# Second layer of a four-layer graph network: weights one step later in double buffers, updates two steps later, half of the moments taken in the first layer

### What is the reference?

```python
def _layernorm(x, axis=-1, eps=1e-05):
    m = jnp.mean(x, axis=axis, keepdims=True)
    v = jnp.var(x, axis=axis, keepdims=True)
    return (x - m) / jnp.sqrt(v + eps)

# first layer
q, k, v = h @ Wq.T, h @ Wk.T, h @ Wv.T
rel = adj.T * (q @ k.T);  rel = rel / norm(rel, axis=2)
x = x + rel @ v

# second layer, F = 256, ALPHA = 0.2
h = h @ W
s1, s2 = h @ a[:F], h @ a[F:]
e = leaky_relu(s1[:, :, None] + s2[:, None, :], ALPHA) * adj
att = softmax(e, axis=2)
x = x + elu(att @ h + beta * h)

# third layer: x + norm_adj @ (h @ weight) + bias
# fourth layer: x + eight-head attention, mask adj, with biases
```

### Which lines change?

Attention weights of the second layer are turned and applied three steps after their product instead of two, the elu exponential four steps after it instead of three, and the update of x six instead of four; scores, exponentials, weights, negated maxima and sums have two buffers. VectorE's step has a new order: the update first, then mask, the reciprocal of the pair before, leaky, the weights of the pair before, maximum, then statistics. The statistics of even pairs are taken in the first layer's odd steps (`moments_even`), four pairs to one inverse root on GpSimd (`root_even`); those of odd pairs are spread over two steps (`moments_odd`). GpSimd waits in each step for VectorE's weights before its addition and its centring, which now comes after the addition. VectorE's first-layer loop is unrolled. In the diff, buffer and semaphore declarations, the wider `mhalf` and the renamed buffer in `turn_prob` are cut.

```diff
...
@@ -75,10 +80,10 @@
         tT = sb("tT", [128, C, 2, N])
         valb = [sb(f"val{b}", [128, 2, D + 2]) for b in range(4)]
         val = valb[0]
-        leaky_e = sb("leaky_e", [128, 2, N])
+        leaky_b = [sb(f"leaky_e{b}", [128, 2, N]) for b in range(2)]
         masked_e = sb("masked_e", [128, 2, N])
-        exp_e = sb("exp_e", [128, 2, N])
-        att = sb("att", [128, 2, N])
+        exp_b = [sb(f"exp_e{b}", [128, 2, N]) for b in range(2)]
+        att_b = [sb(f"att{b}", [128, 2, N]) for b in range(2)]
         attT = sb("attT", [128, 2, N])
         exp_u = [sb(f"exp_u{b}", [128, 2, D]) for b in range(2)]
         neg_u = sb("neg_u", [128, 2, D])
@@ -226,6 +232,66 @@
                 ins = nc.gpsimd.tensor_scalar(xnb[b][:, g, :], x_of(p, g), nmean[:, b, g:g + 1],
                                               rstd[:, b, g:g + 1], ALU.add, ALU.mult)
             ins.then_inc(xn_ready, 1)
+
+        def root_even(pool, q):
+
+            pool.wait_ge(l1_even_stats, q + 1)
+            part = slice(8 * q, 8 * q + 8)
+            nc.gpsimd.tensor_tensor(rstd_even[:, part], vare_even[:, part], mhalf[:, :], ALU.pow).then_inc(l1_even_root, 1)
+
+        def root_odd(pool, p):
+
+            inverse_root(pool, p // 2, l1_stats_ready, l1_rstd_ready, (p // 2) % 2)
+
+        def centre_first(pool, p, turned, freed):
+
+            if p % 2:
+                b = (p // 2) % 2
+                pool.wait_ge(l1_rstd_ready, p // 2 + 1)
+                scalars = [(nmean[:, b, g:g + 1], rstd[:, b, g:g + 1]) for g in range(2)]
+            else:
+                pool.wait_ge(l1_even_root, p // 8 + 1)
+                scalars = [(nmean_even[:, p + g:p + g + 1], rstd_even[:, p + g:p + g + 1]) for g in range(2)]
+            pool.wait_ge(turned, freed)
+            for g in range(2):
+                ins = nc.gpsimd.tensor_scalar(xnb[p % 2][:, g, :], x_of(p, g), *scalars[g], ALU.add, ALU.mult)
+            ins.then_inc(l1_xn_ready, 1)
+
+        def moments_even(dve, k):
+
+            dve.wait_ge(l0_x_done, 2 * k + 1)
+            if k > 0:
+                dve.wait_ge(l1_even_step, 2 * k)
+            for g in range(2):
+                ins = nc.vector.bn_stats(stats_even[:, g, :], x_of(2 * k, g))
+            ins.then_inc(l1_even_step, 1)
+            dve.wait_ge(l1_even_step, 2 * k + 1)
+            for g in range(2):
+                ins = nc.vector.bn_aggr(mv_even[:, k, g, :], stats_even[:, g, :])
+            ins.then_inc(l1_even_step, 1)
+            if k % 4 == 3:
+                q, pairs = k // 4, slice(k - 3, k + 1)
+                dve.wait_ge(l1_even_step, 2 * k + 2)
+                mean, var = (mv_even[:, pairs, :, i].rearrange("p k g -> p (k g)") for i in range(2))
+                part = slice(8 * q, 8 * q + 8)
+                nc.vector.scalar_tensor_tensor(nmean_even[:, part], mean, -2.0, mean, ALU.mult, ALU.add)
+                nc.vector.scalar_tensor_tensor(vare_even[:, part], var, EPS, var, ALU.add, ALU.max).then_inc(l1_even_stats, 1)
+
+        def moments_odd(dve, i, g):
+
+            b = i % 2
+            if g == 0 and i < 2:
+                dve.wait_ge(l0_xn_ready, PAIRS - 1 + i)
+            elif g == 0:
+                dve.wait_ge(l1_xn_ready, 2 * i - 2)
+            ins = nc.vector.bn_stats(stats[:, b, g, :], x_of(2 * i + 1, g))
+            if g == 1:
+                ins.then_inc(l1_step, 1)
+                dve.wait_ge(l1_step, 2 * i + 1)
+                for g in range(2):
+                    ins = nc.vector.bn_aggr(mv[:, b, g, :], stats[:, b, g, :])
+                ins.then_inc(l1_step, 1)
+                root_argument(dve, i, l1_step, l1_stats_ready, b)
 
         def gather_nodes(pe, ps, p, src, xn_ready):
 
@@ -513,12 +579,15 @@
 
                 for p in range(1, PAIRS - 2):
                     step(p, p % 2)
+                    if p % 8 == 1 and p > 1:
+                        root_even(pool, p // 8 - 1)
                 for n in range(2):
-                    inverse_root(pool, n, l1_stats_ready, l1_rstd_ready, n)
                     inverse_norm(PAIRS - 3 + n)
-                    pool.wait_ge(tr_done, PAIRS - 1 + n)
-                    centre(pool, n, n, l1_rstd_ready, l1_xn_ready)
+                    if n % 2:
+                        root_odd(pool, n)
+                    centre_first(pool, n, tr_done, PAIRS - 1 + n)
                 inverse_norm(PAIRS - 1)
+                root_even(pool, PAIRS // 8 - 1)
 
             @block.vector
             def _(dve):
@@ -644,9 +713,12 @@
                         constants()
                     if p > 1:
                         weight_low(p - 2)
-                with dve.Fori(3, PAIRS // 2 - 2) as j:
-                    step(2 * j + 1, 1)
-                    step(2 * j + 2, 0)
+                    if p % 2:
+                        moments_even(dve, p // 2)
+                for p in range(7, PAIRS - 3):
+                    step(p, p % 2)
+                    if p % 2:
+                        moments_even(dve, p // 2)
                 for n, p in enumerate(range(PAIRS - 3, PAIRS)):
                     if p + 1 < PAIRS:
                         low_part(p + 1, (p + 1) % 2)
@@ -654,12 +726,13 @@
                     mask(p, p % 2)
                     update(p - 1)
                     low_v(p)
-                    if n < 2:
-                        dve.wait_ge(xn_ready, p + 2)
-                        layer_norm_stats(dve, n, l1_step, l1_stats_ready, n)
+                    if n != 1:
+                        moments_even(dve, p // 2)
+                    else:
+                        moments_odd(dve, 0, 0)
+                        moments_odd(dve, 0, 1)
                 relation_low(PAIRS - 1)
-                dve.wait_ge(l1_xn_ready, 1)
-                layer_norm_stats(dve, 2, l1_step, l1_stats_ready)
+                moments_odd(dve, 1, 0)
                 update(PAIRS - 1)
 
 
@@ -674,7 +747,7 @@
             l1_pt_ready, l1_x_done, l1_att_done = pt_ready, x_done, att_done
             stats_ready, rstd_ready = l1_stats_ready, l1_rstd_ready
             HT, HG, PT, EE, UU = bank[0], banks[:, 1:3, :], bank[3], bank[4], bank[5:8]
-            nmax, rsum, rinv = small[:, 0:2], small[:, 2:4], small[:, 4:6]
+            nmax_b, rsum_b, rinv = [small[:, 0:2], small[:, 8:10]], [small[:, 2:4], small[:, 6:8]], small[:, 4:6]
 
             def attend(p):
                 nc.tensor.wait_ge(l1_pt_ready, p + 1)
@@ -713,15 +786,15 @@
 
                 def step(p):
                     product(p)
-                    if p >= 2:
-                        turn_prob(p - 2)
+                    if p >= 3:
+                        turn_prob(p - 3)
                     if p + 1 < PAIRS:
                         turn(p + 1)
                     else:
                         gather_nodes(pe, HT, 0, xn, l2_xn_ready).then_inc(l2_yt_done, 1)
                     spread(p)
-                    if p >= 2:
-                        attend(p - 2)
+                    if p >= 3:
+                        attend(p - 3)
 
                 pe.wait_ge(l0_x_done, PAIRS)
                 pe.wait_ge(consts_ready, 1)
@@ -730,8 +803,9 @@
                     step(p)
                 pe.wait_ge(val_ready, PAIRS)
                 gather_nodes(pe, bank[1], 1, xn2, l2_xn_ready).then_inc(l2_yt_done, 1)
-                turn_prob(PAIRS - 2)
-                attend(PAIRS - 2)
+                for p in (PAIRS - 3, PAIRS - 2):
+                    turn_prob(p)
+                    attend(p)
                 turn_prob(PAIRS - 1)
 
             @block.scalar
@@ -752,10 +826,10 @@
 
                 def softmax_exp(p):
                     act.wait_ge(nmax_ready, p + 1)
-                    act.wait_ge(prob_ready, since(p))
-                    for g in range(2):
-                        ins = nc.scalar.activation(exp_e[:, g, :], leaky_e[:, g, :], ACT.Exp, bias=nmax[:, g:g + 1],
-                                                   accum_out=rsum[:, g:g + 1])
+                    act.wait_ge(prob_ready, since(p - 1))
+                    for g in range(2):
+                        ins = nc.scalar.activation(exp_b[p % 2][:, g, :], leaky_b[p % 2][:, g, :], ACT.Exp,
+                                                   bias=nmax_b[p % 2][:, g:g + 1], accum_out=rsum_b[p % 2][:, g:g + 1])
                     ins.then_inc(exp_ready, 1)
 
                 def elu_negative(p):
@@ -771,27 +845,30 @@
 
                 def step(p):
                     copy_h(p)
-                    if p >= 2:
-                        copy_pT(p - 2)
+                    if p >= 3:
+                        copy_pT(p - 3)
                     if p + 1 < PAIRS:
                         copy_hT(p + 1)
                     if p >= PAIRS - 2:
                         q = p + 2 - PAIRS
                         act.wait_ge(tr_done, PAIRS - 1 + q)
                         relu_norm(act, q, q, xnb[q], l2_shift_ready).then_inc(l2_xn_ready, 1)
-                    if p >= 3:
```

(110 more changed lines are left out.)

### Where does the old version spend its time?

One profiled execution on the slowest core, in us unless ns is written; L12 is line 12 of the kernel. 1 busy time (PEld: TensorE's weight loads), 2 busy tenths in 40 slices (PEclk: granted clock), 3 DMA queues, 4 the chain that ended last, 5 costly groups with the idle time before them and its releaser, 6 DMA issues.

```text
span 748.7 us, 22968 instructions
## 1 busy us (share of the span) xinstructions
PE 705.6 (94%) x6938; PEld 653.9 (87%) x6938; DVE 626.1 (84%) x2648; ACT 566.9 (76%) x1900; POOL 473.3 (63%) x610
## 2 busy tenths in 40 slices
PE   6999999998999999779998999999999999999995
PEld 5999999997777777679998899999999999999984
DVE  5888778776899999879998888888888888888863
ACT  3665655654777787747664999999999999999985
POOL 2445445445578778478884766667666676667652
PEclk9999999999999999989999999999999999999999
DMA  7222300000000000000000000000000000000001
GB/s 235 94 84 92 98 0 0 0 0 1 1 1 2 1 2 1 0 1 0 0 0 1 17 16 29 28 28 22 20 28 28 28 15 28 28 28 28 14 29 44
DMA packets 21683, 20.16 MB, mean 27 GB/s; under 512 B 2432, under 2 KB 21632, under 8 KB 21632
## 3 DMA queue, kind: packets, MB, share of 16 engines
q1 hardware_dynamic: 19440, 18.16, 7.6%
q10 hardware_dynamic: 2192, 1.44, 0.7%
HBM read 11.21 MB, written 8.39 MB: 26 GB/s over the span
## 4 chain that ended last, share of the span: by engine, by line
PE 76%; DVE 16%; issue 3%; ACT 2%; POOL 1%; DMA 1%; DVEq 0%; POOLq 0%; ACTq 0%
PE bank L255 42%; PE bank L1076 8%; PE bank L1068 5%; PE bank L1086 4%; PE bank L325 4%; PE bank L154 4%; PE bank L235 3%; PE bank L335 3%; DVE stats L117 3%; DVE xs L856 2%; DVE masked_e L832 2%; DVE leaky_e L837 2%; DVE att L850 2%; DVE small L840 2%; PE bank L245 1%
## 5 line engine op out<-in xcount | busy, mean ns | idle before, releaser
L1146 ACT ACTIVATE prob<-wide,small 128x128 f32<-128x128 f32 x512 | 199.1, 395 | 19.8 <-DVE small L1233 19.8
L1198 POOL TENSOR_TENSOR prob<-prob,small 128x512 f32<-128x512 f32 x128 | 133.3, 1042 | 108.1 <-DVE small L1247 108.1
L143 POOL TENSOR_TENSOR rstd<-vare,mhalf 128x2 f32<-128x2 f32 x128 | 88.8, 694 | 60.0 <-DVE vare L132 60.0
L1233 DVE CUSTOM_DVE_ANT_0 wide<-bank,mbias 128x128 f32<-128x128 f32 x512 | 116.1, 283 | 10.0 <-PE bank L1068 10.0
L226 POOL TENSOR_SCALAR xn<-xs,nmean,rstd 128x256 f32<-128x256 f32 x184 | 101.3, 561 | 11.2 <-POOL rstd L143 10.6
L117 DVE BATCH_NORM_STATS2 stats<-xs 128x6 f32<-128x256 f32 (+1 forms) x256 | 95.5, 415 | 5.7 <-DMA xs<-in_x_dram 4.5
L1146 ACT ACTIVATION_READ_ACCUMULATOR prob<-wide,small 128x1 f32 x512 | 98.3, 192 | 0.0
L1153 ACT COPY probT<-bank 128x512 f32<-128x512 f32 x128 | 72.0, 588 | 6.2 <-PE bank L1076 1.3
L1076 PE MATMUL bank<-ident,prob 128*128 128x128 f32 x512 | 73.9, 276 | 2.3 <-POOL prob L1198 2.3
L492 POOL TENSOR_TENSOR rnorm<-norm,mhalf 128x2 f32<-128x2 f32 x32 | 22.1, 690 | 79.3 <-ACT relsq L433 79.3
L1076 PEld LDWEIGHTS bank<-ident,prob 128*128 128x128 f32 x512 | 57.0, 140 | 9.6 <-issue 5.9
(11 more groups left out here) (141 smaller groups left out, 1823.6 us busy)
## 6 DMA issues: line engine op xcount, KB each, us to landing
out_dram<-xs SPq DMA_DIRECT2D x32, 256.0 KB, 2.1
xs<-in_x_dram SPq DMA_DIRECT2D x29, 256.0 KB, 2.7
xs<-in_x_dram ACTq DMA_DIRECT2D x1, 512.0 KB, 7.4
xs<-in_x_dram ACTq DMA_DIRECT2D x1, 256.0 KB, 3.7
wq<-in_L_gnn_Wq_dram SPq DMA_DIRECT2D x1, 256.0 KB, 3.3
wk<-in_L_gnn_Wk_dram ACTq DMA_DIRECT2D x1, 256.0 KB, 4.6
wv<-in_L_gnn_Wv_dram SPq DMA_DIRECT2D x1, 256.0 KB, 5.9
w<-in_L_gnn_W_dram SPq DMA_DIRECT2D x1, 256.0 KB, 7.2
```

The source lines that it names most:

```text
L143: nc.gpsimd.tensor_tensor(rstd[:, b, :], vare[:, b, :], mhalf[:, :], ALU.pow).then_inc(rstd_ready, 1)
L1146: ins = nc.scalar.activation(prob[:, r, i, :], wide[:, r, i, :], ACT.Exp, bias=nmax[r][:, i:i + 1], scale=-1.0, accum_out=rsum[r][:, i:i + 1])
L1198: nc.gpsimd.tensor_tensor(prob[:, r, :, :], prob[:, r, :, :], rinv[r].unsqueeze(2).to_broadcast([128, QUAD, N]), ALU.mult).then_inc(prob_r ...
L1233: nc.vector.tensor_tensor_reduce(out=wide[:, r, i, :], in0=SS[r][:, i * N:(i + 1) * N], in1=mbias[:, :], scale=-1.0, scalar=3e38, op0=ALU. ...
```

### How long did it take before?

| what | value |
|---|---|
| median of 3 runs | 752.18 us |
| profiled execution, its own time | 750.46 us |
| its span in the trace | 748.7 us |
| busy share of the span: TensorE, VectorE, ScalarE, GpSimd | 94%, 84%, 76%, 63% |
| granted TensorE clock, mean | 0.993 |
| first layer, 120 to 150 us: TensorE and VectorE busy | 30.00 and 23.48 us of 30 |
| VectorE, one pair of the second layer: statistics (both graphs) | 0.74 us |
| ... aggregation (both graphs), mean and variance arguments | 0.25 us, 0.16 us, 0.16 us |
| ... mask, leaky, maximum | 0.60, 0.44, 0.42 us |
| ... reciprocal, weights, update of x | 0.16, 0.61, 0.68 us |
| GpSimd, one pair: inverse root, centring, addition | 0.70, 1.10, 1.44 us |
| end of the first layer, VectorE: last low relation part, statistics, last update start at | 177.20, 177.53, 178.83 us |
| drain: last exponential of the scores, last update of x, first output product of the third layer start at | 313.06, 322.31, 326.94 us |

### What happened to the run time?

The edit hardly moved the run time (-0.39%).

The changed kernel takes 749.16 us, the median of 8 runs (747.29 to 751.46), against 752.3 us before (8 runs, 751.04 to 754.15): 0.9961 of the time, 95% interval 0.9946 to 0.9975. The profiled execution took 751.46 us, the slowest of the eight, at a mean granted clock of 0.982; the fastest had 0.993. So the two spans (749.4 us after, 748.7 before) are not compared; what follows compares stages up to the third layer.

What follows compares the result with a forecast made beforehand. TensorE's own loop was taken to bound the second layer at 3.83 us a step: -7.6 us there, +1.2, +0.3 and +1.5 given back, sum -4.6, from 752.2 to about 747.5 us; range 743.5 to 751.0.

Steps and rivals of the forecast that it cites:

- TensorE's loop becomes the limit, at 3.83 us a step: Second layer: product, ScalarE's copy, spread, attend, product sets the new pace; 28 steps take 107.2 us, the layer's change is -7.6.
- VectorE gets under this pace because half of the moments leave it (about 3.3 us): Second layer: moments leave VectorE for every second pair, 0.65 us a pair, so that it needs some 3.3 us.
- the filled gaps: Second layer, VectorE: other work put between mask, leaky and maximum, counted within the 3.3 us without a size of its own.
- The moments of pair 30 cost 1.2 us at the change of layer: End of first layer: these moments stand ahead of the last low relation part, which ran straight into the last outputs; +1.2 us.
- The first layer hardly sees the others, +0.3: First layer: 1.3 us of moments every second step delay the low part 0.45 us, which TensorE hardly sees; +0.3 us.
- The drain costs 1.5 more: End of second layer: its drain holds one attend and two updates more; +1.5 us.

### Why was the prediction right in its sum and wrong in several of its steps?

The forecast was 747.5 us (743.5 to 751.0) and faster; the changed kernel took 749.16 us, 0.9961 of 752.3 us (interval 0.9946 to 0.9975), so it gained 3.1 us where 4.6 were forecast.

**Main cause of the gain.** The second layer's step fell from 4.05 to 3.83 us, which is worth 7.50 us from product 1 to product 31. It comes from VectorE's new order in a deeper pipeline, together with GpSimd's wait for VectorE's weights; the moved moments were not needed for it. With the new order and depth but every pair's moments left in the second layer, the step was 3.83 us and the kernel took 745.31 us beside 751.57 before. With depth and buffers but VectorE's old order (and GpSimd timed as before) the step was 4.07 us and the time 750.76 us beside 751.7. In these traces a VectorE operation that reads its neighbour's result starts after that ends (0.03 to 0.04 us behind the leaky operation and the reciprocal), while one that doesn't overlaps it by about 0.09 us. Alternating the operations of two pairs saves 0.27 us a step at these two places and costs 0.03 at another; the step differs by 0.24. That depth is what makes two pairs available is read from the code: the new order was not run at the old depth.

**Main cause of what was given back.** Beside the new order, the moments taken in the first layer gained nothing and cost about half of the possible win: without them the kernel took 0.9912 of the time before (interval 0.9877 to 0.9947), with them 0.9961. On VectorE those of pair 30 stand ahead of the last low relation part, which the last outputs of the first layer wait for: TensorE waited 2.62 us for its last outputs instead of 1.39. Then its clock fell to half, and product 0, the second layer's first multiplication by the weights, ran wholly at that clock (granted 0.50 from 180 to 185 us, 3.81 us instead of 2.01). Product 1 started 4.09 us later than before the change. With these moments moved behind the last update, and nothing else changed, the wait was 1.39 us again, product 0 took 2.01 us, and the kernel took 744.66 us beside 751.57.

In the two profiled executions the parts add up to the third layer's start, 2.75 us earlier than before: 0.70 lost in the first layer, 1.22 at its end, 2.16 between products 0 and 1, 7.50 won from product 1 to product 31, 0.66 lost behind it.

Step by step, each step of the forecast first:

- *TensorE's loop becomes the limit, at 3.83 us a step, read from the one early step in which VectorE was not late.* Right: 28 steps from product 3 to product 31 took 107.26 us, forecast 107.2. The clock was 1.00 in both stretches.
- *VectorE gets under this pace because half of the moments leave it (about 3.3 us).* The figure is near (16.94 of 20 us busy is 3.24 us a pair), but this relief wasn't needed. The forecast treated the filled gaps as a small extra and the moments as the main relief; with all the moments kept, VectorE was 18.90 us busy of 20 and the step still 3.83 us. This is the step that failed in mechanism: the gain was ascribed mainly to a part that this kernel could do without. With the old second layer and only the moments moved, the kernel took 763.83 us, since GpSimd's addition then met VectorE's leaky operation (1.47 us instead of 0.43) in every second step; whether the moved moments would pay there with the addition held back, no run shows.
- *The moments of pair 30 cost 1.2 us at the change of layer.* The delay itself was sized well, 1.22 us (181.69 against 180.47 with them moved away). Left out was the clock: product 1 followed product 0 after 5.35 us instead of 3.19, 2.16 us more. This is the mis-sized term: 3.38 us against 1.2.
- *The first layer hardly sees the others, +0.3.* They cost 0.7 us: from one copy of `tT` to the same copy 23 steps later 117.89 us, before 117.19.
- *The drain costs 1.5 more.* From product 31 to the third layer's first output product it was 23.52 us, before 22.86, so 0.66 more. With the same second layer it was 21.65 us in the kernel with the moments of pair 30 moved away, and 22.17 in the one with all moments left in the second layer, both less than before. So the 1.5 us are not seen, and two of three traces have the other sign. In the changed kernel's trace the clock was at 0.50 from 310 to 315 us, where applying the weights of one pair took 2.07 us instead of 1.13; the trace before has a slow stretch in its drain too (0.66 from 315 to 320 us), and whether the change moved it or chance did, the runs don't tell.

That the sum came out within its range is in part luck. The pace was read from TensorE's own loop, so it held although the reason given for VectorE's relief was the lesser one; and the fall of the clock that was left out (2.16 us) was in part made up by the drain (0.84 us less than forecast).

GpSimd's wait was not priced at all. Without it the kernel took 755.38 us beside 751.57, 6 us more than the changed kernel's 749.16: the addition then meets VectorE's weights (1.63 us for 0.61) and leaky operation (1.16 for 0.43). The Trainium skill, "GPSIMD Engine Reference", section "Specifications", says that GpSimd shares its SBUF interfaces with VectorE and contends with instructions that have two SBUF inputs. The traces agree: the weights and the leaky operation have two (the leaky operation reads the same tensor twice), and grow. The mask has one input in PSUM and keeps its 0.60 us, although an addition starts 0.24 us after it.

### What carries over to other kernels?

When one in-order engine is full, look first at whether its neighbours in program order depend on each other: a pipeline one step deeper, with double buffers, lets operations of two items alternate, and here gave more than the same with work moved away (745.31 against 749.16 us). Work moved to a "free" engine time must not land ahead of the last item of a stage, where nothing hides it; a delay of 1.2 us there cost 3.4 in the trace, as TensorE's clock fell behind the longer wait. And whenever VectorE's timing shifts, check where GpSimd's two-input operations now start; a wait for a VectorE operation that they must not meet can be worth more than it costs.

### What did the runs show of the hardware?

- An addition of 128x512 on GpSimd, started 0.09 us ahead of a VectorE operation with two SBUF inputs, stretched that from 0.43 to 1.47 us. An addition that started 0.04 or 0.14 us behind it left it at 0.42 or 0.44 us and took 1.51 or 1.44 us itself instead of 1.27. In each case the one that started second was held up: VectorE's operation by 1.04 us, GpSimd's by 0.24 or 0.17.
- TensorE's clock fell from 1.00 to 0.50 (2.4 to 1.2 GHz) at the change of layer in all three profiled kernels that waited 2.6 us ahead of the last outputs and 1.05 us ahead of product 0 (product 0: 3.81, 3.81 and 3.60 us). In the changed kernel it had fallen by 180 us, within the last outputs, ahead of the second wait. With waits of 1.39 or 1.40 and 1.05 us it stayed at 1.00 in four profiles (2.01 us) and fell in one (3.13 us, in the kernel with VectorE's old sequence and a step of 5.50 us). So the longer wait makes the fall likely, and the shorter one doesn't exclude it. The Trainium skill, "TensorE: Matmul & The Clock Gate", section "What's actually happening", calls these the two states of the clock and an idle TensorE the way to the lower one; the traces agree, in the two levels and in that the fall came behind waits of TensorE.
- The eight runs of the changed kernel spread over 4.2 us, in step with their mean granted clock: 747.29 us at 0.993, 748.07 to 748.48 at 0.989, 749.84 and 750.33 at 0.986, 751.07 at 0.984, 751.46 at 0.982. A single trace can thus show the opposite sign of a change of 3 us.
